# Gated attention and quantised MLP block on one core: first sets led ahead of the weights' preparation, a different steady order, and spread last products

### What is the reference?

```python
mask = j_idx % n_q == i_idx                  # one key per query: softmax is 1 there
out = einsum(attn, v) @ Wout + bout          # so: context @ Wv @ Wout + bout
x = x + tanh(g_xattn) * out

h = layernorm(layernorm(x), ln1_g, ln1_b)    # _layernorm outside, layernorm inside
h = act_quant(h) @ ternary(w1).T + b1        # act_quant: 127 / row maximum, rounded
h = gelu(h)
h = layernorm(h, ln2_g, ln2_b)
h = act_quant(h) @ ternary(w2).T + b2
x = x + tanh(g_ffn) * h
# ternary(w) = clip(round(w / mean|w|), -1, 1) * mean|w|
```

### What was edited?

The attention of the first two sets, their statistics and the sum of w1 come in another order, with the sum of w1 ahead of the first residual. Rounding w1 and w2 (scaling and adding a constant that rounds) is done in place by ScalarE and no longer by VectorE; the clamp to -1..1 comes after the transposes, on the fp16 weights (w1), or half in the copy out of PSUM and half behind it (w2). The context of set 2 is loaded ahead of w2. In the steady bodies TensorE, ScalarE, VectorE and the DMA queue take their calls in another order; `d12` gets a third buffer. The last three sets have code of their own: the maxima of the last set are taken without other work between them, its scales come in parts of three tiles and one, the second products of the last two sets go to banks of slots a and b and to `bank_q`, the transposes are issued ahead of the stores, and the last two tiles are stored one by one.

```diff
+        def product_bank(k, t):
+            half = slice(D * (t % 2), D * (t % 2 + 1))
+            if k < S - 2:
+                return bank_f[:, half]
+            if k == S - 2:
+                return bank_q[:, half] if t < 2 else slot_a[:, half]
+            return (slot_a[:, 512:512 + D], slot_a[:, 512 + D:1024], slot_b[:, 0:D],
+                    slot_b[:, 512:512 + D])[t]
+        bodies = range(-3, S + 2)
...
+            for i in range(2, S):
                 if live(i - 3):
-                    store(i - 3, 0)
-                    turn_second(i - 3, 2)
                     turn_second(i - 3, 3)
                 if live(i):
                     turn_first(i)
-                if live(i + 4) and i + 4 > 1:
-                    load_x(i + 4)
-                if live(i + 5) and i + 5 > 2:
-                    load_context(i + 5)
                 if live(i - 2):
                     turn_second(i - 2, 0)
+                if live(i + 4):
+                    load_x(i + 4)
+                if live(i - 2):
                     turn_second(i - 2, 1)
                 if live(i - 3):
                     store(i - 3, 1)
+                if live(i + 5):
+                    load_context(i + 5)
+                if live(i - 2):
+                    turn_second(i - 2, 2)
+                    store(i - 2, 0)
...
+            def store_tile(k, t):
+                cols = slice(t * D, (t + 1) * D)
+                wait(sp, final_done, T * k + t + 1)
+                sp.dma_start(o_v[k][:, cols], res[:, k % 2, t, :]).then_inc(stored[k % 2], 16)
+            turn_second(S - 3, 3)
+            for t in range(T):
+                turn_second(S - 2, t)
+            for t in range(T):
+                turn_second(S - 1, t)
+            store(S - 3, 1)
+            store(S - 2, 0)
+            store(S - 2, 1)
+            store(S - 1, 0)
+            store_tile(S - 1, 2)
+            store_tile(S - 1, 3)
...
+            def round_weights(w):
+                line = (w1_raw, w2_raw)[w][:, :, :].rearrange("p k n -> p (k n)")
+                act.wait_ge(wscaled, w + 1)
+                nc.scalar.activation(line, line, ACT.Copy, bias=ROUND, scale=wscale[:, w:w + 1]) \
...
+                if i == S:
+                    quantise(S - 2, 0)
+                    quantise(S - 2, 1)
+                    take_rows()
+                    quantise(S - 2, 2)
+                    quantise(S - 2, 3)
+                    for t in range(T):
+                        quantise(S - 1, t)
+                    return
+                if i == S + 1:
+                    take_rows()
+                    return
                 if i == -3:
                     return
                 if i == -2:
                     take_context(1, 0)
                     take_context(1, 1)
+                    round_weights(0)
+                    weight_copy(0)
...
                 if live(i):
                     for t in range(T):
                         quantise_first(i, t)
-                if i == 0:
-                    weight_copy(0)
-                    weight_copy(1)
+                if live(i + 3):
+                    take_context(i + 3, 0)
+                if i <= S:
                     take_rows()
-                if 0 < i <= S:
-                    take_rows()
-                if live(i + 3) and i > 0:
-                    take_context(i + 3, 0)
                 if live(i - 2):
                     quantise(i - 2, 0)
                     quantise(i - 2, 1)
-                if live(i + 3) and i > 0:
+                    quantise(i - 2, 2)
+                if live(i):
+                    gelu(0)
+                    square(0)
+                    gelu(1)
+                    square(1)
+                    gelu(2)
+                    square(2)
+                    gelu(3)
+                    square(3)
+                if live(i + 3):
                     take_context(i + 3, 1)
-                if live(i):
-                    for t in range(T):
-                        gelu(t)
-                        square(t)
                 if live(i - 2):
-                    quantise(i - 2, 2)
                     quantise(i - 2, 3)
...
-                    nc.vector.tensor_scalar(raw(w), raw(w), wscale[:, w:w + 1], ROUND, ALU.mult,
-                                            ALU.add).then_inc(wround_steps, 1)
-                else:
-                    dve.wait_ge(wround_steps, w + 1)
-                    nc.vector.tensor_scalar(raw(w), raw(w), ROUND + 1.0, ROUND - 1.0, ALU.min,
...
+                half = w2T[:, 4 * n:4 * n + 4, :].rearrange("p k d -> p (k d)")
                 dve.wait_ge(wT_done, 3 + n)
-                nc.vector.tensor_scalar(w2T[:, 4 * n:4 * n + 4, :].rearrange("p k d -> p (k d)"),
-                                        slot_c[:, :], -ROUND, None, ALU.add).then_inc(w2T_copied, 1)
+                nc.vector.tensor_scalar(half, slot_c[:, :], -ROUND, 1.0, ALU.add, ALU.min) \
+                    .then_inc(w2T_copied, 1)
+            def clamp_second(n):
+                half = w2T[:, 4 * n:4 * n + 4, :].rearrange("p k d -> p (k d)")
+                dve.wait_ge(w2T_copied, n + 1)
+                nc.vector.tensor_scalar(half, half, -1.0, None, ALU.max).then_inc(w2T_clamped, 1)
...
-                        out=res[:, k % 2, t, :], in0=bank_f[:, D * (t % 2):D * (t % 2 + 1)],
-                        scalar=d12[:, (k + 1) % 2, 1, t:t + 1], in1=x1[:, k % SETS, t, :], op0=ALU.mult,
+                        out=res[:, k % 2, t, :], in0=product_bank(k, t),
+                        scalar=d12[:, (k + 1) % 3, 1, t:t + 1], in1=x1[:, k % SETS, t, :], op0=ALU.mult,
                         op1=ALU.add).then_inc(final_done, 1)
+                if i == S:
+                    for t in range(T):
+                        row(S - 1, t)
...
                     statistics(0, 2)
                     statistics(0, 3)
                     join(0)
-                    sum_weights(0)
+                    scale_weights(0)
                     residual(1, 0)
-                    scale_weights(0)
                     statistics(1, 0)
                     statistics(1, 1)
-                    round_weights(0, 0)
+                    residual(1, 1)
+                    statistics(1, 2)
+                    statistics(1, 3)
+                    join(1)
                     return
                 if i == -1:
                     shift_first(0)
                     first_max(0)
-                    residual(1, 1)
                     dve.wait_ge(consts, 12)
                     dve.wait_ge(wscaled, 1)
                     scales()
-                    statistics(1, 2)
-                    statistics(1, 3)
-                    join(1)
-                    round_weights(0, 1)
+                    clamp_first(0)
+                    clamp_first(1)
+                    sum_weights(1)
+                    scale_weights(1)
                     return
                 if i == 0:
                     shift_first(1)
                     first_max(1)
                     scales()
-                    sum_weights(1)
...
                     residual(i + 2, 1)
                     statistics(i + 2, 2)
                     statistics(i + 2, 3)
+                    join(i + 2)
                 if live(i - 1):
                     row(i - 1, 0)
-                    if live(i + 2):
-                        join(i + 2)
-                    row_max(i - 1, 0)
-                    row(i - 1, 1)
-                    row_max(i - 1, 1)
-                    if i == S:
-                        scales(slice(1, 2), slice(0, 2))
-                    row(i - 1, 2)
-                    row_max(i - 1, 2)
                 if live(i - 3):
                     final(i - 3, 2)
                     final(i - 3, 3)
                 if live(i - 1):
+                    row_max(i - 1, 0)
+                    row(i - 1, 1)
+                    row_max(i - 1, 1)
+                if i == S:
+                    scales(slice(1, 2), slice(0, 2))
+                if live(i - 1):
+                    row(i - 1, 2)
+                    row_max(i - 1, 2)
                     row(i - 1, 3)
                     row_max(i - 1, 3)
                 if i == S:
...
+                if i == S:
+                    turn_rows()
+                    correction(S - 1, 0)
+                    correction(S - 1, 1)
+                    for t in (2, 3):
+                        second_product(S - 3, t)
+                        second_bias(S - 3, t)
+                    correction(S - 1, 2)
+                    for t in (0, 1):
+                        second_product(S - 2, t)
+                        second_bias(S - 2, t)
+                    correction(S - 1, 3)
+                    for t in (2, 3):
+                        second_product(S - 2, t)
+                        second_bias(S - 2, t)
+                    second_product(S - 1, 0)
+                    return
+                if i == S + 1:
+                    turn_rows()
```

(150 more changed lines are left out.)

65 lines of the change are left out of this document (30 added, 35 removed).

### What did one profiled run look like?

How to read it: one execution, slowest core, us unless ns; L and a number is a source line. 1 busy time by engine, 2 the same in 40 slices (tenths; PEclk the granted TensorE clock), 3 DMA queues, 4 the chain that set the end, 5 groups by cost and what they waited for, 6 DMA issues and landing times. The chain is left out here.

```text
span 411.7 us, 5770 instructions
## 1 busy us (share of the span) xinstructions
PE 315.3 (77%) x1661; PEld 201.2 (49%) x1690; DVE 299.3 (73%) x520; ACT 274.2 (67%) x443; POOL 268.2 (65%) x298
## 2 busy tenths in 40 slices
PE   2976827759798989797979797989897666665553
PEld 2855516343556565555555554656464434332232
DVE  0168395978788989797979798979798858565710
ACT  2113672666878887878787888969695959594220
POOL 4052669386878887878787888787777868484100
PEclk9998987997989998989999999989898969695785
DMA  7665213325385756566665657490707161715173
GB/s 236 240 247 191 61 49 83 102 50 130 83 176 121 184 124 158 139 144 139 144 151 131 160 123 178 106 201 28 154 27 153 53 127 52 129 52 103 62 127 94
DMA packets 97974, 51.56 MB, mean 125 GB/s; under 512 B 86567, under 2 KB 88800, under 8 KB 97942
## 3 DMA queue, kind: packets, MB, share of 16 engines
q1 hardware_dynamic: 97046, 51.14, 50.6%
q10 hardware_dynamic: 896, 0.04, 0.1%
HBM read 21.78 MB, written 8.41 MB: 73 GB/s over the span
## 5 line engine op out<-in xcount | busy, mean ns | idle before, releaser
L343 POOL TENSOR_TENSOR y<-u,g_bc 128x1024 f32<-128x1024 f32 x64 | 151.4, 2368 | 41.5 <-ACT u L512 40.9
L681 DVE TENSOR_TENSOR y<-y,slot_c 128x1024 f32<-128x1024 f32 x64 | 77.8, 1216 | 47.3 <-PE slot_c L929 31.5
L968 PE MATMUL bank_f<-w2T,q2T 128*128 128x256 f16 x512 | 78.8, 308 | 9.9 <-DMA q2T<-q 7.6
L685 DVE TENSOR_REDUCE amax<-y 128x1 f32<-128x1024 f32 x64 | 77.6, 1213 | 1.8
L493 ACT ACTIVATE q<-y,scale 128x1024 f16<-128x1024 f32 x64 | 69.9, 1142 | 12.8 <-DMA q2T<-q 9.7
L520 ACT ACTIVATE junk<-u,usum 128x1024 bf16<-128x1024 f32 x64 | 73.5, 1149 | 2.1
L968 PEld LDWEIGHTS bank_f<-w2T,q2T 128*128 128x128 f16 x512 | 55.7, 109 | 29.9 <-issue 10.2
L512 ACT ACTIVATE u<-slot_a,d 128x1024 f32<-128x1024 f32 x32 | 35.4, 1107 | 38.3 <-PE slot_a L957 38.3
L929 PE MATMUL slot_c<-ln_rows,rows 128*128 128x512 bf16 x112 | 41.7, 447 | 16.2 <-ACT rows L503 8.9
L904 PE MATMUL slot_a<-wvo,ctxT 128*128 128x256 f32 x208 | 51.4, 380 | 0.0
L726 DVE SCALAR_TENSOR_TENSOR res<-bank_f,d,x 128x256 f32<-128x256 f32 x64 | 27.8, 476 | 19.2 <-PE bank_f L971 19.2
(11 more groups left out here) (113 smaller groups left out, 449.6 us busy)
## 6 DMA issues: line engine op xcount, KB each, us to landing
c_in<-in_ctx SPq DMA_DIRECT2D x16, 512.0 KB, 5.0
x_in<-in_x SPq DMA_DIRECT2D x16, 512.0 KB, 3.5
out<-res SPq DMA_DIRECT2D x32, 256.0 KB, 2.0
y<-in_L_ffn_w SPq DMA_DIRECT2D x2, 1024.0 KB, 9.1
u<-in_L_xattn_Wkv SPq DMA_DIRECT2D x2, 512.0 KB, 6.2
u<-in_L_xattn_Wout SPq DMA_DIRECT2D x2, 512.0 KB, 7.5
q2T<-q SPq DMA_TRANSPOSE x64, 3.3
g_bc<-in_L_ffn_ln_g SPq DMA_DIRECT2D x1, 512.0 KB, 4.5
```

The lines of the kernel that those rows point to most:

```text
L343: nc.gpsimd.tensor_tensor(y[:, k % 3, t, :], u[:, t, :], g2_bc[:, :], ALU.mult).then_inc(gain2_done, 1)
L681: nc.vector.tensor_tensor(line, line, slot_c[:, :], ALU.add).then_inc(y_done, 1)
L685: nc.vector.tensor_reduce(amax[:, 1, t:t + 1], y[:, k % 3, t, :], AX.X, ALU.max, apply_absolute_value=True).then_inc(amax2_done, 1)
L968: nc.tensor.matmul(acc, q2T[:, t, j, :], w2T[:, j, :], start=(j == 0), stop=False)
```

### What were the times without the change?

| | before |
|---|---|
| median of 3 runs | 415.7 us (414.34 to 415.91) |
| profiled execution, own time | 413.45 us |
| its span in the profile | 411.7 us |
| mean granted TensorE clock | 0.893 |
| busy: TensorE, VectorE, ScalarE, GpSimd | 315.3, 299.3, 274.2, 268.2 us |

### Did it help?

The kernel now needs 11.4% less time.

The changed kernel takes 368.6 us (367.4 to 369.0) against 415.8 us for the kernel before on the same chip: the ratio is 0.886, with a 95% interval of 0.882 to 0.890. It is 47 us faster than before. The profiled execution took 367.37 us, with a span of 365.5 us and a mean granted clock of 0.958.

The account below looks back on a forecast made before the run. No engine was taken as full in the steady part; one set's loop across engines sets the pitch. 415.7 - 15 (pitch) - 8 (start) - 9 (tail) = 383.7 us, say 384; range 373 to 400.

Parts of the forecast that it names:

- the tail: Last sets: five banks and transposes ahead of the stores, instead of one shared bank and queued transposes, should save 9 us.
- the start: First sets: 6 us from the 28.5 us between the first two Gelus, against a later pitch of 20, plus 2 us.
- The steady pitch: Steady part, 13 pitches: from a mean of 20.06 us to about 18.9 us, 15 us saved.
- the forecast way from the rows copy to the first Gelu: Steady sets: 4.36 us at full clock, to lose the context transpose and one correction ahead of the first hidden product.
- The forecast's reason for the steadier clock: Steady sets: a transpose and a second product put into TensorE's wait for the rows, so its clock falls less.
- VectorE as the next limit: Steady part: VectorE's chain from rows to hidden product binds next and prevents more than the pitch of about 18.9 us.
- an earlier w1: Start: w1 ready earlier, estimated at 2 us more saved.
- The way to the other side: Quantisations and roundings delay each set 0.5 us, the start 3; second product awaits its transpose: 419 us; slower 0.03.

### Why the forecast had the direction and missed the size

**The outcome.** The kernel took 368.6 us, 47 us less than before, where a gain of 31.7 us to 384 us was forecast. Of the 46.2 us by which the profiled span fell, 18.2 us come from a shorter pitch between set 2 and set 15, 15.6 us from a start that no longer holds up the first three sets, and 12.4 us from the tail. The main cause is the steady order: in it TensorE's granted clock no longer falls while the sets still have attention to do (1.00 instead of 0.94 from set 2 to 13), and each set's loop is shorter at the same clock. The step of the forecast that failed is the start.

**The steady pitch: direction right, a little small.** Forecast was a pitch of 18.9 instead of 20.06 us, 15 us in all, from a shorter way between the rows and the first hidden product and from a clock that falls less. Measured were 18.66 us and 18.2 us. Both the clock and the order count, with nearly equal shares. When useless matmuls alone filled TensorE's wait in the old order, the clock went to 1.00, the pitch from set 2 to 12 fell from 19.99 to 19.19 us, and the kernel from 414.7 to 405.1 us; the new order gives 18.41 us over the same sets. That is 0.80 us a set for the clock and 0.78 for the order. In the middle of the run, where the pitch at a full clock went from 19.23 to 18.27 us, 0.44 us of this lie on the forecast way from the rows copy to the first Gelu (4.36 to 3.92 us), and 0.51 us between that Gelu and the next rows copy (14.87 to 14.36 us), where the forecast counted nothing.

The forecast's reason for the steadier clock was that a context transpose and a second product fill TensorE's wait for the rows. A context transpose stood ahead of that wait already in the old order; new is the third tile's second product, and the wait fell from 1.61 to 0.29 us. With that product put back behind the rows the wait was 1.3 us again, yet the clock stayed at 1.00 from set 2 to 12. The pitch there was 18.87 us, and the kernel took 375.4 us: 0.46 of the order's 0.78 us hang on that call. What holds the clock in the new order stays open.

Where the clock did fall, eight second products took 1.91 us instead of 1.04, and one such group stood, with two corrections, a context transpose and the hidden product itself, on the way to the Gelu, which took 6.0 instead of 4.36 us. The Trainium skill, page "TensorE: Matmul & The Clock Gate", section "Wait — 56ns, not 53.3ns?", puts the time between back-to-back starts at the columns over 1.2 GHz in the slow state and at the columns over 2.4 GHz plus about 2.5 ns in the fast one; for eight times 256 columns that is an estimated 0.83 us of difference, and the trace has 0.87.

**VectorE as the next limit: it fits, and was not tried.** It was named as what binds next, and it is busy 19.15 of 20 us in the changed kernel, after 17.46 before. No run here gave VectorE less to do.

**The start: this step failed.** The forecast took 6 us from the 28.5 us between the first two sets, by holding it against a pitch of 20, and 2 us for an earlier w1: 8 us, where 15.6 were measured up to set 2's first Gelu (98.25 to 82.61 us; the same old start reached it at 97.15 to 99.25 us in three other profiles). Measured were 9.1 us between the first two sets (to 19.42 us), 3.8 us ahead of the first Gelu, and 2.8 us in the next pitch, which the sum put at nothing. The old start was compared with the old pitch, when all of these stretches were to get nearly the new one.

With w2's preparation put back between the first two sets, the gap between them grew again by 6.0 us and the kernel took 373.1 us; so w2 is the larger part of the 9.1. The other 3.1 us were not taken apart by a run. The traces offer a source that the forecast did not see: in the kernel before, two small operations of VectorE for the second set's scales took 2.22 and 2.17 us while GpSimd multiplied 128x1024 elements beside them, and 0.17 and 0.12 us in the changed kernel, where they ended as GpSimd began. In two more profiles of the old start three of them were that long and the gap was 30.9 us.

Of the 3.8 us ahead of the first Gelu, 1.7 us go with a fall of the clock near 34 us, which happened in the kernel before and in one other profile of the same start and not in two more. The new order gave about 1.3 us of the rest: with only the sum of w1 put back behind the first statistics, the first Gelu came 0.9 us later, counted from ScalarE's copy of the product of wv and wout, an early event that both kernels share, and the total (371.0 us, runs from 365.6 to 374.6) did not tell it from the changed kernel. The 2.8 us of the next pitch were not tried.

**The tail: mechanism right, 9 us forecast, 12.4 measured.** The forecast saw one step of 3.32 us repeated because the last two transposes waited behind a store. The queue's order was wider than that one step: with only the last set's first store moved behind them the kernel took 409.8 instead of 414.7 us and the tail 4.0 us less, and with all stores of the last sets moved 408.6 instead of 415.6 us and 6.1 us less. The remaining 6.2 us are left to the five banks, the new order of scales and products, and the clock. In the kernel with all stores moved, products and finals still take turns on the one bank, and TensorE is busy 28.9 us in the tail at a clock of 0.74; in the changed kernel it is 23.0 us at 0.83. How much each gives was not measured.

**The way to the other side did not happen.** It had three quantisations hold back the first Gelu. They take 3.23 us, but the Gelu follows the rows copy by 3.92 us instead of 4.36, as TensorE was still the last to be ready. ScalarE's rounding of 2.00 us does stand ahead of the first Gelu, where 3 us were feared. It filled an idle stretch: with it moved behind the Gelus, together with the rest of w2's preparation, that Gelu came only 0.2 us earlier, counted from the same early copy.

### What carries over to other kernels?

Price each stretch of a pipeline at the pitch that the changed kernel will have, the start and the last sets included, and not at the old one. A wait of TensorE's can cost twice, once as a wait and once in the clock behind it; to part the two, fill the wait with matmuls that nobody reads and look at the granted clock and at the pitch. Where one queue takes both loads for the critical chain and stores that nobody waits for, list what stands ahead of each critical transfer, as one store in the wrong place was worth 4 us here and all of them 6. Before an early stretch is compared between two profiles, count it from an event that both share: here up to 2.5 of 3.8 us were there without the change.

### What did the runs show of the hardware?

- Nearly the same idle time of TensorE had different outcomes in the kernel before: behind 1.61 us (at 211.0) the granted clock went to 0.50, behind 1.63 us (at 231.4) it stayed at 1.00. In the changed kernel with a second product put back, a wait of 1.3 us in each of ten sets left it at 1.00 throughout.
- One fall cost about 1.2 us in a set: the old order's pitch was 19.23 us where the clock stayed (237.67 to 256.90), and 20.4 us where it fell in set after set.
- Rounding 128x2048 fp32 elements in place took ScalarE 2.00 us, and VectorE took 1.27 us for the same in the kernel before. The two clamps of 128x1024 fp16 that replaced an fp32 pass over 128x2048 of 1.20 us took VectorE 0.76 us together (w1).
- Operations of VectorE on 128x8 elements that take 0.12 to 0.17 us elsewhere took 2.17 and 2.22 us in the kernel before, at 50.19 and 52.56 us, inside 7.12 us in which GpSimd multiplied 128x1024 fp32 elements three times.
